# A selective-scan kernel: the softplus chain moved off TensorE, SP's transfers reordered, the diagonals laid in four transfers a half

## The chip, the cores and the metric

The kernel runs on one core of a Trainium2 chip. What is measured is the device time of one execution in microseconds. Engines: TensorE (PE, its weight loads PEld), VectorE (DVE), ScalarE (ACT), GpSimd (POOL), and SyncE (SP), which here only issues transfers.

## The reference, cut to what matters

Input `x` is (32, 96, 56, 56), float32. Layer 0 is a ConvNeXt block on whole images. Layer 1 normalises each channel, applies SiLU, cuts the image into 8 x 8 windows (64 tokens each, 1568 windows in all) and runs a two-dimensional selective scan on each window:

```python
xz = _ln(xh) @ in_proj_w                       # 96 -> 2 * 192
xc, z = jnp.split(xz, 2, axis=-1)
xc = silu(conv3x3_depthwise(xc) + conv_b)      # u
xs = stack([x0, x1, x0[::-1], x1[::-1]])       # 4 directions k: rows, columns, both backwards
dts, Bs, Cs = split(einsum('bkdl,kcd->bkcl', xs, x_proj_w))   # 6, 16, 16 channels
delta = jax.nn.softplus(einsum('bkrl,kdr->bkdl', dts, dt_w) + dt_b)
A = -jnp.exp(A_logs)
# for each of 64 tokens, 192 channels d and 16 states n:
h = h * jnp.exp(delta * A) + (delta * u) * B
y = sum_n(h * C);  y = y + D * u
y = _ln(y0 + y1 + y2 + y3) * silu(z);  out = x + alpha * (h_in + y @ out_proj_w)
```

## The kernel before

Layer 0 and layer 1 run one after the other. The change touches layer 1 alone.

**Tiles and steps.** A tile is 8 windows, 512 tokens; there are NT = 196. A tile has two phases, f = 0 (by rows) and f = 1 (by columns), each with both senses h. The 192 channels are 3 blocks j of 64, or 6 blocks J of 32. A phase has 12 units (J, h) of two steps s, so a tile has 48 steps p. On each engine `body(b)` writes out the 48 steps of tile b in order, and in each step also what is due for the neighbouring tiles b - 1 and b + 1, by tables of step numbers (`S_CEN`, `S_XIN`, `CHAINS`, `DUT`, ...). All engines run their queues in order, and meet through semaphores.

**A step.** TensorE's step p makes the product for step p + 1 (`inputs`, L1098, `dbu`): B lies as a diagonal in the tile `dg`, so that a matmul with the transposed `delta * u` (`du_t`) gives `delta * u * B` for 128 rows (4 groups of states by 32 channels) and 1024 columns. `dbu` has two PSUM buffers, so the product for p + 1 waits for scan p - 1. ScalarE makes the decays `exp(delta * A)` of step p + 4 into `state` (`decays`, L1323, two activations; `state` has 6 slots of one unit). VectorE does the scan of step p (`scan`, L1554). GpSimd multiplies by C (`times_c`, L1015) once in two steps. TensorE sums over the states of step p - 6 (`sum_states`, L1116) into `yb`, and ScalarE copies `yb` out (`y_bank`).

**The bank `pp`.** All other products of the tile share one PSUM bank, `pp`, in the order of the list `PP`: a product waits until the use before it has been read (`free_bank`, `pp_ready`, `pp_read`). Uses: `cen`, `var` (layer norm; VectorE's `normalise` reads `var`), `xin`, `cv` (convolution), `xd` (dts, B and C), `s` (product with dt_w), `m` and `n` (below), `d` (transposes of `delta * u` into `du_t`), `z`, `yf`, `ymean`, `yvar`, `yout`. B's columns go through their own bank `b_t`.

**The softplus chain.** There are six chains a tile, (f, j), at the steps `CHAINS`: (6, 1, 0), (12, 1, 1), (18, 1, 2), (33, 0, 0), (40, 0, 1), (46, 0, 2). With first step c: at c TensorE's `steps_of` (L1185) and ScalarE's |x| into `sp_a`, max(x, 0) into `sp_r`, exp(-|x|) into `sp_y` (L1393 to L1396). At c + 1 ScalarE takes two logarithms, ln(1 + b y) for two b, into `sp_w` and `sp_v` (L1404, L1405). At c + 3 and c + 5 TensorE sums, for one half of the columns each, -|x| and the two weighted logarithms with three matmuls against scaled identities (`exponent`, L1192), and ScalarE takes Exp of the sum into `sp_w` (`small_part`, L1411). At c + 4 in its own list GpSimd adds `sp_r` and `sp_w` to the step size `dd` (`step_size`, L1023) and multiplies by `u` (`times_u`, L1036, L1038).

**SP's queue.** The step sizes go out to DRAM (`dlx`) and come back spread over rows and states (`dl`), four transfers of 256 KB (`both_halves`). B goes out to `dgx` with one line of DRAM for a row (`b_rows_out`) and comes back as diagonals (`diagonals`): row r is read from 16 r elements further back, so its 16 values of B land at its own place, and zeros around them. Each half h takes eight transfers of 16 rows, 256 columns wide. A half may be laid when the phase before has had its last product from it (steps 0 to 3, 8 to 11, 16 to 19 of a phase use h = 0; the others h = 1), and is wanted four steps later. C comes back by `c_rows` into `cc`, `xs` are shifted rows for the convolution, `xa` is the tile's input, and `res` (the same buffer) the base that the output is added to.

Of the kernel before, what the change touches and what calls it, by code (L numbers as in the profile page):

```python
# [7 lines left out]
ALU = mybir.AluOpType  # L8
# [51 lines left out]
SP_B = (0.28829348, 0.93149294)  # L60
SP_P = (0.26548769, 0.45459964)
# [482 lines left out]
N_CONSTS = 37  # L544
PARTS = [(2 * JB, 0), (JB, 2 * JB)]

PP = [("d01", 0), ("m02", 0), ("cen", 1), ("n02", 0), ("var", 1), ("s10", 0), ("xin0", 1), ("d02", 0),
# [17 lines left out]
DIAG_ROWS = 16  # L565
DIAG_PITCH = 512
# [7 lines left out]
def layer1(nc, ln_g, ln_b, in_w, conv_w, conv_b, xproj_w, dt_w, dt_b, A_logs, Ds, on_g, on_b, out_w, alpha,  # L574
           act_d, base_d, cd, out, NT):
    ctx = ExitStack()
    with ctx:
# [6 lines left out]
        def sem(name):  # L584
# [30 lines left out]
        minus = sb("minus", [128, 3, 128])  # L615
# [15 lines left out]
        sp_r = sb("sp_r", [128, 2, TOK])  # L631
        sp_a = sb("sp_a", [128, TOK])
        sp_y = sb("sp_y", [128, TOK])
        sp_w = sb("sp_w", [128, TOK])
        sp_v = sb("sp_v", [128, TOK])
# [20 lines left out]
        b_t = ps("b_t", [128, TOK])  # L656
# [11 lines left out]
        (sp_exp, sp_act, dl_done, hd_done, resets_in) = [  # L668
            sem(n + "_1") for n in "sp_exp sp_act dl_done hd_done resets_in".split()]
# [7 lines left out]
        (bt_ready, bs_done, dbu_ready, da_done, scan_done, hc_done, ysum_done, ye_done) = [  # L677
            sem(n + "_1") for n in "bt_ready bs_done dbu_ready da_done scan_done hc_done ysum_done ye_done".split()]
# [41 lines left out]
        def summed_by(T, f, j):  # L720

            name = f"n{f}{j}"
            return uses_before(T - dict(PP)[name], name)
# [35 lines left out]
        with nc.Block() as block:  # L759

            @block.sync
            def _(sp):
# [96 lines left out]
                def both_halves(T, f, j):  # L859
# [55 lines left out]
                def body(b):  # L915
                    if has(b):
                        diagonals(b, 0, 1)
# [27 lines left out]
                    if has(b + 1):  # L945
                        c_rows(b + 1, 0, 0)
# [6 lines left out]
                    if has(b + 1):  # L953
                        both_halves(b + 1, 0, 1)
# [13 lines left out]
            def _(pool):  # L968
# [5 lines left out]
                for buf, v in ((dt_l, 0.0), (xp_l, 0.0), (out_l, 0.0), (center, -1.0 / C), (mean, 1.0 / C),  # L974
                               (eye3, 0.0), (ident, 0.0), (mask, 0.0), (dg, 0.0), (pick_b, 0.0), (one_row, 0.0), (eps1, LNEPS),
                               (ones, 1.0), (resets, RESET), (minus, 0.0), (xs, 0.0), (yf, 0.0),
                               (zi, 0.0), (mean_y, 1.0 / DN), (skip_l, 0.0)):
                    nc.gpsimd.memset(buf[:], v).then_inc(consts, 1)
                    n += 1
# [8 lines left out]
                for i, weight in enumerate((1.0, *SP_P)):  # L988
                    fill_diag(minus[:, i, :], 0, [[-1, 128]], fill=-weight).then_inc(consts, 1)
                    n += 1  # L990
# [27 lines left out]
                def step_size(T, f, j):  # L1018

                    pool.wait_ge(pp_read, summed_by(T, f, j) + 1)  # L1020
                    if later(chain(T, f, j)):
                        pool.wait_ge(dl_out, chain(T, f, j) * 16)
                    nc.gpsimd.tensor_tensor(dd[:, 0, :], sp_r[:, (f + j) % 2, :], sp_w[:], ALU.add).then_inc(dl_done, 1)  # L1023

# [21 lines left out]
                def body(b):  # L1046
                    for p in range(STEPS1):
                        if has(b):
                            times_c(b, p)
                        for T, f, j in chains_at(b, p, L_U):  # L1050
                            step_size(T, f, j)
# [13 lines left out]
            def _(pe):  # L1065
# [569 lines left out]
```

## Time and profile before

| | |
|---|---|
| time, median of 3 runs | 33,503.62 us (33,483.45 to 33,550.88) |
| the profiled execution's own time | 33,541.96 us |
| its span | 33,540.1 us, 997,521 instructions |
| busy share: TensorE, VectorE, ScalarE, GpSimd | 88%, 73%, 73%, 74% |
| granted TensorE clock, mean | 0.939 of 2.4 GHz |
| transfers | 3,479 MB, mean 104 GB/s |

The profile is of one execution. Layer 0 takes the first tenth of the span, and from there the slices look alike, so one window in the middle stands for all tiles. Where it names a line, it is a line of the kernel above.

### The profile page before, as it was taken

To read this page: it belongs to the slowest core of one execution; us is meant where nothing else is said; L and a number is where in the kernel's file an instruction comes from. 1 tells how busy PE (TensorE), PEld (TensorE's weight loads), DVE (VectorE), ACT (ScalarE), POOL (GpSimd) and SP (SyncE) were. 2 spreads that over 40 slices of the span, in tenths; PEclk is the share of its full clock that TensorE was granted. 3 is DMA by queue.
4 is the path that set the end of the run, shared out by engine and by line. 5 is a ranking of instruction groups with operands and counts; after the bars stand their busy time and mean duration, and the time that the engine had idled before them with its cause. 6 is when DMAs were issued, how large, how long until landed. Compare 5 with 4: busy or idle time off the path is not lost.

```text
span 33540.1 us, 997521 instructions
## 1 busy us (share of the span) xinstructions
PE 29600.9 (88%) x406126; PEld 12427.8 (37%) x406126; DVE 24391.9 (73%) x15375; ACT 24481.2 (73%) x39394; POOL 24873.4 (74%) x7409
## 2 busy tenths in 40 slices
PE   9998888888888888888888888888888888888888
PEld 2332333333333333333333333333333333333333
DVE  7886777777777777777777777777777777777776
ACT  4554777777777777777777777777777777777777
POOL 0000888888888888888888888888888888888887
PEclk9999999999999999999999999999999999999999
DMA  3333555555555555555555555555555555555555
GB/s 84 90 90 75 107 105 105 103 107 106 107 107 105 107 104 108 104 108 105 107 107 107 107 104 107 103 108 104 107 107 106 107 104 107 105 108 105 106 106 97
DMA packets 5791437, 3479.01 MB, mean 104 GB/s; under 512 B 3903360, under 2 KB 5107712, under 8 KB 5766336
## 3 DMA queue, kind: packets, MB, share of 16 engines
q1 hardware_dynamic: 5779408, 3345.25, 51.4%
q8 instruction: 3409, 55.85, 0.7%
q0 software_dynamic: 8560, 77.41, 0.7%
q14 instruction: 60, 0.49, 0.0%
HBM read 2736.75 MB, written 472.59 MB: 96 GB/s over the span
## 4 chain that ended last, share of the span: by engine, by line
PE 42%; issue 19%; POOL 11%; ACT 11%; DMA 5%; SPq 3%; DVE 1%; POOLq 0%; ACTq 0%
PE dbu L1098 15%; POOL state L1015 9%; PE yb L1116 8%; PE pp L1192 8%; ACT state L1323 4%; DMA dg<-dgx 3%; POOL dd L1023 2%; DMA dlx<-dd 2%; SPq L912 2%; PE pp L1165 2%; PE pp L1173 1%; PE pp L1214 1%; PE pp L1221 1%; SPq L868 1%; PE pp L1174 1%
## 5 line engine op out<-in xcount | busy, mean ns | idle before, releaser
L1554 DVE TENSOR_TENSOR_SCAN state<-state,dbu 128x1024 f32<-128x1024 f32 x9408 | 21046.6, 2274 | 8363.0 <-PE dbu L1098 8307.0
L1015 POOL TENSOR_TENSOR state<-state,cc 128x2048 f32<-128x2048 f32 x4704 | 21267.7, 4547 | 1596.5 <-DVE state L1554 1594.8
L1098 PE MATMUL dbu<-dg,du_t 64*32 64x256 f32 x301056 | 10745.7, 398 | 2942.1 <-issue 2179.8
L1323 ACT ACTIVATE state<-dl,a_neg 128x512 f32<-128x512 f32 x18816 | 12347.8, 712 | 24.0 <-PE yb L1116 3.1
L1098 PEld LDWEIGHTS dbu<-dg,du_t 64*32 64x32 f32 x301056 | 4968.7, 109 | 9376.8 <-issue 8275.1
L1116 PE MATMUL yb<-state,mask 128*32 128x512 f32 x37632 | 5454.6, 654 | 6.4 <-POOL state L1015 5.2
L1023 POOL TENSOR_TENSOR dd<-sp_r,sp_w 128x512 f32<-128x512 f32 x1176 | 1501.3, 1277 | 3735.6 <-ACT sp_w L1411 3735.6
L1411 ACT ACTIVATE sp_w<-pp 128x256 f32<-128x256 f32 x2352 | 901.1, 383 | 4138.6 <-PE pp L1192 4135.0
L230 POOL DMA_DIRECT2D act_d<-acted x32 | 16.2, 507 | 3071.3 <-DVE mixed L501 2782.4
L1192 PE MATMUL pp<-sp_a,minus 128*128 128x256 f32 x4704 | 1800.4, 467 | 200.1 <-ACT zi L1385 167.8
L446 DVE SCALAR_TENSOR_TENSOR acc<-image,cw_v,acc 96x432 f32<-96x432 f32 (+2 forms) x2912 | 1687.5, 646 | 0.0
L263 PE MATMUL conv_p<-shifted,cw 128*32 128x424 f32 (+3 forms) x12096 | 1608.6, 531 | 0.4 <-DVE b1g L415 0.4
L1116 PEld LDWEIGHTS yb<-state,mask 128*32 128x32 f32 x37632 | 764.4, 111 | 2147.6 <-issue 1882.3
L1192 PE MATMUL pp<-sp_w,minus 128*128 128x256 f32 x4704 | 1507.0, 404 | 0.0
L1192 PE MATMUL pp<-sp_v,minus 128*128 128x256 f32 x4704 | 1472.8, 396 | 0.0
L1427 ACT ACTIVATE ye<-yb 128x512 f32<-128x512 f32 x1176 | 692.4, 589 | 1017.7 <-PE yb L1116 1017.7
L1192 PEld LDWEIGHTS pp<-sp_a,minus 128*128 128x128 f32 x4704 | 763.7, 204 | 1687.9 <-issue 1655.3
L1185 PE MATMUL pp<-xd,dt_l 128*128 128x512 f32 x2352 | 1325.1, 645 | 2.5 <-ACT xd L1376 1.5
L1192 PEld LDWEIGHTS pp<-sp_w,minus 128*128 128x128 f32 x4704 | 977.6, 208 | 160.0
L1165 PE MATMUL pp<-xs,cw 96*32 96x448 f32 (+1 forms) x7056 | 1004.9, 561 | 12.7 <-DMA xs<-ye 9.1
L1192 PEld LDWEIGHTS pp<-sp_v,minus 128*128 128x128 f32 x4704 | 951.8, 202 | 149.9
L1347 ACT ACTIVATE ye<-pp,cbias 64x512 f32<-64x512 f32 x588 | 401.3, 682 | 824.9 <-PE pp L1165 822.4
(175 smaller groups left out, 27041.2 us busy)
## 6 DMA issues: line engine op xcount, KB each, us to landing
dl<-dlx SPq DMA_DIRECT2D x4704, 256.0 KB, 4.6
cc<-cd SPq DMA_DIRECT2D x3136, 256.0 KB, 5.9
dg<-dgx SPq DMA_DIRECT2D x6272, 64.0 KB, 4.5
dlx<-dd SPq DMA_DIRECT2D x1176, 252.0 KB, 3.3
shifted<-in_x SPq DMA_DIRECT2D x384, 392.0 KB, 12.6
xs<-ye SPq DMA_DIRECT2D x1176, 112.0 KB, 4.3
xs<-ye SPq DMA_DIRECT2D x588, 128.0 KB, 3.4
image<-in_x SPq DMA_DIRECT2D x32, 1176.0 KB, 24.3
```

What stands on the lines that cost most here:

```text
L263: last = nc.tensor.matmul(dst[:, :, lo:hi], cw[:, cb * PCOLS + w, :], src.rearrange("p (i j) -> p i j", j=W)[:, :, lo + e:hi + e], start=t ...
L446: nc.vector.scalar_tensor_tensor(dst, src, weight, dst, ALU.mult, ALU.add).then_inc(tap_done, 1)
L1015: nc.gpsimd.tensor_tensor(its, its, cc[:, h, :, :].rearrange("p s x -> p (s x)"), ALU.mult).then_inc(hc_done, 1)
L1023: nc.gpsimd.tensor_tensor(dd[:, 0, :], sp_r[:, (f + j) % 2, :], sp_w[:], ALU.add).then_inc(dl_done, 1)
L1098: last = nc.tensor.matmul(dst.rearrange("p m t -> p t m"), du_t[its, j, col:col + JC], by_time[:, :, MG * g:MG * g + MG], start=True, stop ...
L1116: last = nc.tensor.matmul(bank[JC * m:JC * m + JC, :].rearrange("p (k q t) -> p k q t", k=2, t=WPX), mask[:], src[:, ::-1, ::-1, ::-1] if ...
L1165: last = nc.tensor.matmul(windows(pp[32 * q:32 * q + 32, :])[:, :, :, a:c], cw[:, 3 * cb + d, :], windows(xs[:, 2 * (cb % 3) + cb // 3, :] ...
L1185: nc.tensor.matmul(pp[:], dt_l[:, f, j, :], xd[:, f, :], start=True, stop=True).then_inc(pp_ready, 1)
L1192: last = nc.tensor.matmul(pp[:, cols], minus[:, i, :], part[:, cols], start=i == 0, stop=i == 2)
L1323: nc.scalar.activation(state[:, slot, :, m * WPX:m * WPX + WPX].rearrange("p (q k) t -> p q k t", k=2), by_place(dl[:, J // 2, 2 * h + J % ...
L1411: nc.scalar.activation(sp_w[:, cols], pp[:, cols], ACT.Exp).then_inc(pp_read, 1)
L1554: nc.vector.tensor_tensor_scan(its, its, dbu[p % 2][:], 0.0, ALU.mult, ALU.add).then_inc(scan_done, 1)
```

## The change

Softplus is computed with another formula: with y = exp(-|x|), log(1 + y) is taken as y * (LOG_BASE + exp(-LOG_POWER * ln((y + LOG_SHIFT)^2 + LOG_CONST) + LOG_GAIN)). ScalarE does Square, Ln and Exp, VectorE the product with y and the sum with max(x, 0). TensorE's six matmuls a chain go. The product with dt_w gets a bank of its own, `sp_p`, in the place of `b_t`; the intermediate Exp goes there too, and VectorE works on it there. B's columns now go through `pp`. `CHAINS` and `DUT` move the last two chains from steps 40 and 46 to 37 and 43, and `cen`, `var`, `normalise` and `xin0` some steps later. On SP the transfer to `dlx` (`steps_out`) is separated from those to `dl`, and the order is new. `DIAG_ROWS` goes from 16 to 32, with `wide = DIAG_ROWS * NS`, so that each row of `dg` is written 512 columns wide.

```diff
-PP = [("d01", 0), ("m02", 0), ("cen", 1), ("n02", 0), ("var", 1), ("s10", 0), ("xin0", 1), ("d02", 0),
-      ("m10", 0), ("n10", 0), ("s11", 0), ("xin1", 1), ("d10", 0), ("m11", 0), ("n11", 0), ("s12", 0),
-      ("yf1", -1), ("d11", 0), ("m12", 0), ("cv0", 1), ("n12", 0), ("cv1", 1), ("ymean", -1), ("d12", 0),
-      ("yvar", -1), ("xd0", 1), ("s00", 1), ("xd1", 1), ("m00", 1), ("n00", 1), ("yout", -1), ("s01", 1),
-      ("d00", 1), ("z0", 1), ("m01", 1), ("z1", 1), ("n01", 1), ("s02", 1), ("yf0", 0)]
-
-S_CEN, S_VAR, S_NORM = 2, 4, 6
+PP = [("cen", 1), ("b1", 0), ("var", 1), ("d02", 0), ("xin0", 1), ("xin1", 1), ("d10", 0), ("yf1", -1), ("d11", 0),
+      ("cv0", 1), ("cv1", 1), ("ymean", -1), ("d12", 0), ("yvar", -1), ("xd0", 1), ("xd1", 1), ("b0", 1),
+      ("yout", -1), ("d00", 1), ("z0", 1), ("z1", 1), ("d01", 1), ("yf0", 0)]
+
+S_CEN, S_VAR, S_NORM = 4, 7, 9
...
-S_XIN, S_CONV, S_SILU, S_XD, S_Z = [7, 13], [22, 25], 26, [32, 34], [43, 44]
-
-CHAINS = [(6, 1, 0), (12, 1, 1), (18, 1, 2), (33, 0, 0), (40, 0, 1), (46, 0, 2)]
-DUT = {0: (0, 0, 1), 8: (0, 0, 2), 14: (0, 1, 0), 20: (0, 1, 1), 28: (0, 1, 2), 42: (1, 0, 0)}
-L_LOG, L_SUMS, L_U = 1, (3, 5), 4
-SUM_COLS = TOK // 2
+S_XIN, S_CONV, S_SILU, S_XD, S_Z = [10, 13], [22, 25], 26, [32, 34], [43, 44]
+
+CHAINS = [(6, 1, 0), (12, 1, 1), (18, 1, 2), (33, 0, 0), (37, 0, 1), (43, 0, 2)]
+DUT = {8: (0, 0, 2), 14: (0, 1, 0), 20: (0, 1, 1), 28: (0, 1, 2), 40: (1, 0, 0), 46: (1, 0, 1)}
+L_SQUARE, L_LOG, L_POWER, L_TIMES, L_STEP, L_U = 1, 1, 2, 3, 4, 4
...
-DIAG_ROWS = 16
-DIAG_PITCH = 512
+DIAG_ROWS = 32
+DIAG_PITCH = 528
...
-        b_t = ps("b_t", [128, TOK])
+        sp_p = ps("sp_p", [128, TOK])
...
                     if has(b):
-                        diagonals(b, 0, 1)
                         c_rows(b, 0, 1)
                     if has(b - 1):
                         load_base(b)
                     if has(b):
-                        both_halves(b, 0, 2)
+                        b_rows_out(b, 1)
+                        steps_out(b, 1, 0)
                         both_halves(b, 1, 0)
-                        b_rows_out(b, 1)
                     if has(b + 1):
                         shift_rows(b)
                     if has(b):
+                        steps_out(b, 1, 1)
                         both_halves(b, 1, 1)
                         diagonals(b, 1, 0)
                         c_rows(b, 1, 0)
+                        steps_out(b, 1, 2)
+                        diagonals(b, 1, 1)
                         both_halves(b, 1, 2)
-                        diagonals(b, 1, 1)
                         c_rows(b, 1, 1)
                     if has(b + 1):
                         c_out(b, 0)
                         c_out(b, 1)
                         b_rows_out(b + 1, 0)
+                        steps_out(b + 1, 0, 0)
                         both_halves(b + 1, 0, 0)
+                        steps_out(b + 1, 0, 1)
+                        both_halves(b + 1, 0, 1)
                     if has(b - 1):
                         store(b, 0)
                     if has(b + 1):
                         diagonals(b + 1, 0, 0)
+                        c_rows(b + 1, 0, 0)
                     if has(b - 1):
                         store(b, 1)
                     if has(b + 1):
-                        c_rows(b + 1, 0, 0)
+                        diagonals(b + 1, 0, 1)
+                        steps_out(b + 1, 0, 2)
+                        both_halves(b + 1, 0, 2)
...
-                    if has(b + 1):
-                        both_halves(b + 1, 0, 1)
...
-                def exponent(b, T, f, j, half):
-                    free_bank(b, f"{'mn'[half]}{f}{j}")
-                    pe.wait_ge(sp_act, chain(T, f, j) + 1)
-                    cols = slice(SUM_COLS * half, SUM_COLS * half + SUM_COLS)
-                    for i, part in enumerate((sp_a, sp_w, sp_v)):
-                        last = nc.tensor.matmul(pp[:, cols], minus[:, i, :], part[:, cols], start=i == 0, stop=i == 2)
-                    last.then_inc(pp_ready, 1)
+                def steps_of(T, f, j):
+
+                    c = chain(T, f, j)
+                    if later(c):
+                        pe.wait_ge(dl_done, c)
...
+                    nc.tensor.matmul(sp_p[:], dt_l[:, f, j, :], xd[:, f, :], start=True, stop=True).then_inc(sp_due, 1)
...
+                def shifted_square(T, f, j):
+                    act.wait_ge(sp_exp, chain(T, f, j) + 1)
+                    nc.scalar.activation(sp_a[:], sp_y[:], ACT.Square, bias=log_bias[:, 0:1]).then_inc(sp_sq, 1)
+
+                def logarithm(T, f, j):
+                    act.wait_ge(sp_sq, chain(T, f, j) + 1)
+                    nc.scalar.activation(sp_a[:], sp_a[:], ACT.Ln, bias=log_bias[:, 1:2]).then_inc(sp_ln, 1)
+
+                def power(T, f, j):
+                    act.wait_ge(sp_ln, chain(T, f, j) + 1)
+                    nc.scalar.activation(sp_p[:], sp_a[:], ACT.Exp, scale=-LOG_POWER, bias=log_bias[:, 2:3]).then_inc(sp_act, 1)
...
                 def body(b):
                     for p in range(STEPS1):
+                        for T, f, j in chains_at(b, p, L_SQUARE):
+                            shifted_square(T, f, j)
+                        for T, f, j in chains_at(b, p, L_POWER):
+                            power(T, f, j)
                         if p < STEPS1 - AHEAD and has(b):
                             decays(b, p + AHEAD)
...
+                def small_part(T, f, j):
+                    dve.wait_ge(sp_act, chain(T, f, j) + 1)
+                    nc.vector.scalar_tensor_tensor(sp_p[:], sp_p[:], LOG_BASE, sp_y[:], ALU.add, ALU.mult).then_inc(sp_mul, 1)
+
+                def step_size(T, f, j):
+
+                    c = chain(T, f, j)
+                    dve.wait_ge(sp_mul, c + 1)
+                    if later(c):
+                        dve.wait_ge(dl_out, c * 16)
+                        dve.wait_ge(hd_done, c)
+                    nc.vector.tensor_tensor(dd[:, 0, :], sp_p[:], sp_r[:], ALU.add).then_inc(dl_done, 1)
```

Both VectorE functions stand at the head of their step, ahead of `normalise` and the scan. In ScalarE's step the logarithm stands after the other work and ahead of `gate_silu` (S_ZSILU = 38), as the logarithms did before.

## Rows read from the trace of the kernel before

**Rows 1.** The page: its span, and two lines of the transfers.

```profile
span 33540.1 us, 997521 instructions
...
dl<-dlx SPq DMA_DIRECT2D x4704, 256.0 KB, 4.6
...
dg<-dgx SPq DMA_DIRECT2D x6272, 64.0 KB, 4.5
```

**Rows 2.** Busy us by engine (PE, PEld, DVE, ACT, POOL), granted clock, DMA share, GB/s.

```profile
10000.00:25000.00 15000.00, 13193.88 (x194068) 5675.79 (x194047) 10813.31 (x5263) 11320.68 (x18505) 12327.20 (x3605) 0.94 0.55 106
20066.00:20080.00 14.00, 12.79 (x190) 5.54 (x194) 11.75 (x7) 12.76 (x21) 12.30 (x3) 1.00 0.06 10
20050.00:20056.00 6.00, 2.96 (x40) 0.96 (x40) 0.75 (x1) 1.91 (x3) 4.78 (x2) 0.53 1.15 200
```

**Rows 3.** Groups of instructions in 10000 to 25000 us.

```profile
L1015 POOL TENSOR_TENSOR state<-state,cc 128x2048 f32<-128x2048 f32 x2340 | 10579.5, 4547 | 787.7 <-DVE state L1554 786.9
L1554 DVE TENSOR_TENSOR_SCAN state<-state,dbu 128x1024 f32<-128x1024 f32 x4677 | 10463.6, 2274 | 4118.7 <-PE dbu L1098 4087.1 <-ACT state L1323 12.2
...
L1023 POOL TENSOR_TENSOR dd<-sp_r,sp_w 128x512 f32<-128x512 f32 x584 | 745.5, 1277 | 1792.6 <-ACT sp_w L1411 1792.6
...
L1411 ACT ACTIVATE sp_w<-pp 128x256 f32<-128x256 f32 x1168 | 447.5, 383 | 2044.0 <-PE pp L1192 2042.2
L1404 ACT ACTIVATE sp_w<-sp_y,ones 128x512 f32<-128x512 f32 x584 | 415.9, 712 | 2.4
...
L1396 ACT ACTIVATE sp_y<-sp_a 128x512 f32<-128x512 f32 x583 | 367.6, 631 | 18.5
...
L1563 DVE TENSOR_TENSOR yf<-yf,pp 128x512 f32<-128x512 f32 x196 | 123.3, 670 | 0.0
...
L1575 DVE SCALAR_TENSOR_TENSOR xa<-pp,alp,xa 96x512 f32<-96x512 f32 x97 | 72.5, 747 | 42.7 <-PE pp L1229 42.7
```

**Rows 4.** Waits in 10000 to 25000 us: total, times, longest.

```profile
PE dbu L1098 <- issue: 1062.4, 204, 8.1
PE dbu L1098 <- DMA dg<-dgx: 319.7, 92, 5.2
...
DVE state L1554 <- PE dbu L1098: 4087.1, 2159, 9.0
```

**Rows 5.** TensorE in order of time: start us, us, what, and the idle time before.

```profile
20012.80 0.70 PE L1192 MATMUL pp<-sp_a,minus 128*128 128x256 f32 x2
...
20014.29 1.09 PE L1098 MATMUL dbu<-dg,du_t 64*32 64x256 f32 x32
20015.31 1.13 PE L1185 MATMUL pp<-xd,dt_l 128*128 128x512 f32 x2
20016.37 1.09 PE L1098 MATMUL dbu<-dg,du_t 64*32 64x256 f32 x32
...
20053.04 1.96 PE L1098 MATMUL dbu<-dg,du_t 64*32 64x256 f32 x32 [6.30 <-issue]
```

**Rows 6.** SP in order of time.

```profile
20039.69 0.57 SPq L863 DMA_DIRECT2D dlx<-dd  x1
20043.23 1.73 SPq L868 DMA_DIRECT2D dl<-dlx  x4
20045.06 3.65 SPq L912 DMA_DIRECT2D dg<-dgx  x8
```

**Rows 7.** ScalarE in order of time: a chain's three activations, and `gate_silu`.

```profile
20001.39 0.60 ACT L1393 ACTIVATE sp_a<-pp 128x512 f32<-128x512 f32 x1
...
20003.04 1.32 ACT L1323 ACTIVATE state<-dl,a_neg 128x512 f32<-128x512 f32 x2
...
20087.01 1.28 ACT L1365 ACT_TABLE_LOAD   x1
...
20090.67 1.33 ACT L1323 ACTIVATE state<-dl,a_neg 128x512 f32<-128x512 f32 x2
```

**Rows 8.** VectorE in order of time: four scans without a gap.

```profile
20149.90 8.86 DVE L1554 TENSOR_TENSOR_SCAN state<-state,dbu 128x1024 f32<-128x1024 f32 x4 [0.88 <-PE dbu L1098]
```

More of the change, by code:

```diff
@@ L58 @@
 A_LEAST = 1e-20
-SP_B = (0.28829348, 0.93149294)
-SP_P = (0.26548769, 0.45459964)
+LOG_SHIFT = 1.30152351
+LOG_CONST = -0.10026328
+LOG_POWER = 0.28699351
+LOG_GAIN = 0.19829831
+LOG_BASE = -0.06667085
 NSLOT = 6
@@ L718, in turned_by, with picked_by @@
             return uses_before(T - dict(PP)[name], name)
-        def summed_by(T, f, j):
-            name = f"n{f}{j}"
+        def picked_by(T, f):
+            name = f"b{f}"
             return uses_before(T - dict(PP)[name], name)
@@ L975, in _ @@
                                (eye3, 0.0), (ident, 0.0), (mask, 0.0), (dg, 0.0), (pick_b, 0.0), (one_row, 0.0), (eps1, LNEPS),
-                               (ones, 1.0), (resets, RESET), (minus, 0.0), (xs, 0.0), (yf, 0.0),
+                               (ones, 1.0), (resets, RESET), (xs, 0.0), (yf, 0.0),
                                (zi, 0.0), (mean_y, 1.0 / DN), (skip_l, 0.0)):
                     nc.gpsimd.memset(buf[:], v).then_inc(consts, 1)
+                    n += 1
+                for i, v in enumerate((LOG_SHIFT, LOG_CONST, LOG_GAIN)):
+                    nc.gpsimd.memset(log_bias[:, i:i + 1], v).then_inc(consts, 1)
                     n += 1
@@ L1016, in times_c @@
                                             ALU.mult).then_inc(hc_done, 1)
[L1018 to L1023, printed above, removed]
                 def times_u(T, f, j):
@@ L1257, in front @@
                             y_whole(b, b + back, part)
-                    for _, f, j in chains_at(b, p, 0):
-                        steps_of(b, f, j)
-                    for half in range(2):
-                        for T, f, j in chains_at(b, p, L_SUMS[half]):
-                            exponent(b, T, f, j, half)
+                    for T, f, j in chains_at(b, p, 0):
+                        steps_of(T, f, j)
                     if p in DUT:
@@ L1386, in gate_in @@
                                          bias=zbias[0:rows, part:part + 1]).then_inc(pp_read, 1)
-                def softplus(b, f, j):
-                    c = chain(b + 1 - f, f, j)
-                    use = uses_before(b, f"s{f}{j}")
-                    act.wait_ge(pp_ready, use + 1)
-                    nc.scalar.activation(sp_a[:], pp[:], ACT.Abs)
-                    nc.scalar.activation(sp_r[:, (f + j) % 2, :], pp[:], ACT.Relu).then_inc(pp_read, 1)
-                    act.wait_ge(pp_read, use + 1)
-                    nc.scalar.activation(sp_y[:], sp_a[:], ACT.Exp, scale=-1.0).then_inc(sp_exp, 1)
@@ L1398, in logarithms, with softplus @@
-                def logarithms(T, f, j):
-                    c = chain(T, f, j)
-                    act.wait_ge(sp_exp, c + 1)
-                    if later(c):
-                        act.wait_ge(dl_done, c)
-                    nc.scalar.activation(sp_w[:], sp_y[:], ACT.Ln, scale=SP_B[0], bias=ones[:, 0:1])
-                    nc.scalar.activation(sp_v[:], sp_y[:], ACT.Ln, scale=SP_B[1], bias=ones[:, 0:1]).then_inc(sp_act, 1)
-                def small_part(b, T, f, j, half):
-                    act.wait_ge(pp_ready, uses_before(b, f"{'mn'[half]}{f}{j}") + 1)
-                    cols = slice(SUM_COLS * half, SUM_COLS * half + SUM_COLS)
-                    nc.scalar.activation(sp_w[:, cols], pp[:, cols], ACT.Exp).then_inc(pp_read, 1)
+                def softplus(T, f, j):
+                    c = chain(T, f, j)
+                    act.wait_ge(sp_due, c + 1)
+                    nc.scalar.activation(sp_a[:], sp_p[:], ACT.Abs)
+                    nc.scalar.activation(sp_r[:], sp_p[:], ACT.Relu).then_inc(sp_rel, 1)
+                    act.wait_ge(sp_rel, c + 1)
+                    nc.scalar.activation(sp_y[:], sp_a[:], ACT.Exp, scale=-1.0).then_inc(sp_exp, 1)
@@ L1470, in body @@
                             decays(b + 1, p + AHEAD - STEPS1)
-                        if p - 1 in S_BT:
-                            f = S_BT[p - 1]
-                            if has(b + 1 - f):
-                                b_rows(b + 1 - f, f)
                         if p in S_YF:
@@ L1493, in body @@
                                 gate_in(b, S_Z.index(p))
-                        for _, f, j in chains_at(b, p, 0):
-                            softplus(b, f, j)
-                        for half in range(2):
-                            for T, f, j in chains_at(b, p, L_SUMS[half]):
-                                small_part(b, T, f, j, half)
+                        for T, f, j in chains_at(b, p, 0):
+                            softplus(T, f, j)
                         if p in DUT:
@@ L1502, in body @@
                                 inputs_turned(b, b + ahead, f, j)
+                        if p in S_BT:
+                            f = S_BT[p]
+                            if has(b + 1 - f):
+                                b_rows(b + 1 - f, f)
                         for f in range(2):
@@ L1508, in body @@
                         for T, f, j in chains_at(b, p, L_LOG):
-                            logarithms(T, f, j)
+                            logarithm(T, f, j)
                         if has(b - 1):
@@ L1579, in body @@
                     for p in range(STEPS1):
+                        for T, f, j in chains_at(b, p, L_TIMES):
+                            small_part(T, f, j)
+                        for T, f, j in chains_at(b, p, L_STEP):
+                            step_size(T, f, j)
                         if has(b + 1) and p == S_NORM:
```

49 lines of the change are left out of this document (21 added, 28 removed).

## The prediction

> **What bounds the kernel now.** The page gives a span of 33,540 us [rows 1]. I then read the stretches. The window from 10000 to 25000 us [rows 2] is all of one kind, the second layer, and the groups of instructions in it give the scale: GpSimd's 2340 multiplications there, 24 a tile [rows 3], make 97.5 tiles, so a tile takes 15000 / 97.5 = 153.85 us, and 196 of them are nine tenths of the span. Per tile the busy times are TensorE 135.3, GpSimd 126.4, ScalarE 116.1 and VectorE 110.9 us [rows 2]. The next view is the waits: VectorE waits 41.9 us a tile for TensorE's `dbu`, and TensorE itself waits 10.9 us for something the profile cannot name ("issue") and 3.3 us for the transfer of `dg` [rows 4]. Both are one thing. TensorE stands 6.30 us before the `dbu` products at 20053.04 [rows 5], and SP issues the eight `dg` transfers of that half from 20045.06 to 20048.71, which with 4.5 us to landing [rows 1, 6] is 53.1. SP could not issue them earlier, because the transfer of the step sizes stands ahead of them and waits for its operand at 20039.69, and then for its own round trip until 20043.23 [rows 6]. So a tile is about 135 us of TensorE's work, 14.2 us of late diagonals, and some 4 us of small waits. TensorE is the bound, and SP's order comes second.
>
> **What comes off TensorE.** The sums at L1192 are twelve groups of three a tile. One group moves the next product back by 14.29 - 12.80 = 1.49 us [rows 5], so twelve are 17.9 us. That is the low end; where the clock is at 1.2 GHz they take up to twice that, and I take 20 us. TensorE's work becomes about 115 us a tile. The `b` columns only change banks. Laying the diagonals: four transfers of 256 KB a half instead of eight of 64 KB. The nearest row is `dl`, which is four of 256 KB and lands in 4.6 us against 4.5 [rows 1], while eight issues take 3.65 us and four 1.73 [rows 6]; so a half is ready about 2 us sooner if the engines are free. It moves 2 MB more a tile: 106 GB/s x 153.85 us = 16.3 MB becomes 18.4 MB, which at the 200 GB/s of a saturated stretch [rows 2] is 92 us of transfer. DMA is not the bound, but bursts queue. SP's new order issues the second half's diagonals before the wait on the round trip, and the step size comes from VectorE, which isn't backlogged as GpSimd is. Following SP through a tile with these durations: the half wanted at p = 28 is issued once `cc` is (2.8 us after VectorE's step 22 begins), waits for nothing else, queues behind that `cc` and is there some 11 us after that beginning; TensorE wants it 11.6 us after. The half wanted at p = 24 comes 0.7 us late, behind `dl`; the two for the next tile come 1 and 3 us early. The 14.2 us fall to about 1, which TensorE's lead of one product absorbs; I charge nothing.
>
> **What goes to the other engines.** GpSimd loses six additions of 1.28 us [rows 3] and stands at 126.4 - 7.7 = 118.7 us. ScalarE loses per chain two logarithms of 0.71 and two exponentials of 0.38 us [rows 3], and gains a Square, a Ln and an Exp: within 0.63 to 0.71 us each by its neighbours, 1.9 for 2.2, so about 115 us. VectorE gains per chain one scalar_tensor_tensor and one tensor_tensor on PSUM; the nearest rows are 747 and 670 ns [rows 3], together 8.5 us a tile. Its scans follow each other at (8.86 - 2.27) / 3 = 2.2 us [rows 3, 8], 48 x 2.2 = 105.6, and its other work is 110.9 - 107.3 = 3.6. So VectorE needs 117.7 us without a wait. Four engines now lie between 115 and 119 us, and what decides is how their waits interlock.
>
> **The new wait.** The step size is now made in one line of dependent work: TensorE's product at step p, three activations on ScalarE, Square and Ln in its step p+1, Exp at the start of its p+2, and VectorE's two instructions at the head of p+3 and p+4, ahead of the scan. VectorE's queue is in order, so a late Exp holds the scan, and everything behind it. TensorE can't be early: its step p starts with the `dbu` product for p+1, which waits for scan p-1, so it starts when VectorE's step p starts. VectorE then has three scans, 6.6 us. Against that, for the chain at p = 12: dbu product 1.02, the chain's product 1.06 [rows 5], 0.1 to ScalarE, three activations 1.65 [rows 7], Square 0.55, two decays 1.24, the `xi` copy 0.6, Ln 0.6, Exp 0.6 and 0.1: 7.6 us. VectorE stands 1.0. The other chains have more ScalarE and TensorE work in their two steps:
> - p = 6: ScalarE's `var` pair (1.3) waits for a product that stands behind `b` (1.0) and the sum of states (1.3). Ready at 9.3 against 7.2 (VectorE also has `normalise`): 2.1.
> - p = 18: behind the `yf` product (1.8): 8.1 against 6.6: 1.5.
> - p = 33: behind the second `xd` (2.0 on TensorE, 1.4 on ScalarE): 9.3: 2.7.
> - p = 37: `gate_silu` with its two table loads stands in ScalarE's step 38 between Ln and Exp, 90.67 - 87.01 = 3.66 us [rows 7]. Ready at 11.7 against 7.2: 4.5.
> - p = 43: behind `z0` and `z1`: 10.1 against 6.6: 3.5.
>
> The sum is 15.3 us a tile. Also the squares of `y` come behind the Silu at p = 26, and the variance's way TensorE, ScalarE, VectorE at p = 30 to 32 then makes VectorE stand about 1.9 us. Last, TensorE stands some 6 us at p = 40, since `d00` needs the bank that VectorE frees at 41 behind the late Exp. After such a stand the clock was at 1.2 GHz: 0.53 of full in 20050 to 20056 [rows 2], with a product of 32 taking 1.96 us instead of 1.09 [rows 5]. That falls on steps 41 to 43, which are dense: 3 us, between 0 (no fall) and 6 (twice such a place).
>
> Sum: 117.7 + 15.3 + 1.9 + 3 = 137.9 us a tile. That is 15.95 less than 153.85, and over 196 tiles 3,126 us. The profiled execution took 33,542 us, 38 above the median of the three runs; so 33,542 - 3,126 = 30,416, and beside the median 30,380. I say 30,400. The first layer isn't touched.
>
> **Rivals.**
> - *The engines' totals decide.* The waits above overlap or are shorter than I made them, and a tile takes VectorE's or GpSimd's 118 to 119 us and 5 of interlocking: 124 us, 196 x 29.85 = 5,850 saved, 27,700 us. For it: before, ScalarE and VectorE have much idle time, and a delay at one place can be made up elsewhere. Against it: TensorE's lead over VectorE is one step, so VectorE can't catch up a stand. 14 in 100.
> - *The diagonals stay late.* With 1 MB instead of 0.5 a half behind `dl`, `xs` or `cc` in the same queue, at 200 GB/s each MB ahead costs 5 us. All of 14.2 us back: 152.1 us a tile, 33,200; half of it 145 us, 31,800. For it: at 20050 to 20056 the queue is saturated (share 1.15) while TensorE stands. 16 in 100 for 31,800 and above.
> - *The clock falls for good (slower).* TensorE, busy 115 of 138 us with gaps at many steps, could sit at 1.2 GHz for much of a tile. Its work at full clock is about 110 us; at share s of it at half speed it needs 110 x (1 + s) and, with the 20 us of stands, reaches 153.85 at s = 0.22 where no stand is filled, and 0.40 where all are. Against it: the stretch 20066 to 20080 has 1.2 us of gaps in 14 and the clock stays 1.00 [rows 2]; the fall in 20050 to 20056 came after a stand of 6.3. 6 in 100, with 33,600 and above. Beside it, in a sentence that the rest can do without: the Trainium skill (TensorE: Matmul & The Clock Gate, "A second HAM failure mode: psum-queue depth-cycling") says that frequent short idle spells between groups of matmuls, from cycling through PSUM banks, can make the clock go back and forth; by that rule this rival would be the likely one, by rows 2 the gaps of this size leave the clock alone, and the sum goes by the rows.
> - *TensorE was not the bound.* Then nothing moves, 33,500. VectorE's 41.9 us of waiting for `dbu` speak against it: 2 in 100.
>
> **How the numbers follow.** Mine holds 62 in 100, with its own range of 28,900 to 31,800 us (130 to 145 us a tile: the stands from half to one and a half of my sum). The whole range takes in part of the first two rivals: 28,400 to 32,000. About 0.2% is what a measurement of this kernel can tell from no change. Faster 0.92, same 0.02, slower 0.06.
>
> **What would show it.** In the profile after: no L1192, and TensorE's busy time 110 to 118 us a tile; its waits for `dg` under 3 us a tile; a new wait of VectorE's first softplus instruction for ScalarE's Exp, 10 to 17 us a tile, longest at the chain of step 37; GpSimd near 119 us busy. If that wait is under 5 us, the first rival holds. If "issue" before `dbu` is still 10 us, the second. If the granted clock is under 0.85, the third.

## The result

The changed kernel is slower, by 0.7%. Its median of six runs is 33,755 us against 33,497 for the kernel before; the ratio is 1.0072, with a 95% interval of 1.0059 to 1.0085. On another chip it was 1.0069 (1.0053 to 1.0086). The forecast was 30,400 us, with a range of 28,400 to 32,000.

The first view of the profile after is the window from 10000 to 25000 us again, with the columns of [rows 2]:

```profile
10000.00:25000.00 15000.00, 11886.00 (x185589) 4508.41 (x185589) 11384.18 (x6378) 11291.25 (x17785) 11520.29 (x2996) 0.90 0.60 119
```

GpSimd makes 2321 multiplications in it, so 96.7 tiles: a tile takes 155.1 us instead of 153.85. TensorE's work fell, from 135.3 to 122.9 us a tile, but its clock fell too, from 0.94 to 0.90. GpSimd has 119.1, as forecast. VectorE's groups (as in [rows 3]) and the waits (as in [rows 4]) of the same window show where the time is:

```profile
L1542 DVE TENSOR_TENSOR_SCAN state<-state,dbu 128x1024 f32<-128x1024 f32 x4639 | 10385.8, 2273 | 1747.4 <-PE dbu L1096 1733.6
...
L1546 DVE SCALAR_TENSOR_TENSOR sp_p<-sp_p,sp_y 128x512 f32<-128x512 f32 x579 | 405.2, 700 | 1697.7 <-ACT sp_p L1398 1697.7
...
L1555 DVE TENSOR_TENSOR dd<-sp_p,sp_r 128x512 f32<-128x512 f32 x579 | 384.8, 665 | 0.0
```

```profile
DVE yf L1570 <- ACT pp L1434: 168.7, 97, 1.9
...
PE pp L1193 <- DVE xa L1576: 685.4, 96, 7.1
PE pp L1141 <- DMA xa<-act_d: 374.3, 85, 6.7
...
PE dbu L1096 <- issue: 126.0, 96, 4.8
...
PE dbu L1096 <- DMA dg<-dgx: 31.6, 21, 3.7
```

Per tile VectorE waits 17.6 us for the Exp, 17.9 for `dbu` (41.9 before) and 1.7 for the scale of `y`. With 117.7 of its own work that is 154.9 of the 155.1: VectorE's work and its waits now make up the whole tile. The 14.2 us of TensorE's waiting for diagonals [rows 4] have gone, to (126.0 + 31.6) / 96.7 = 1.6. In their place stand TensorE's wait for the tile's input `xa`, 3.9 us, and its wait at `d00` for the bank that VectorE frees late, 7.1 us a tile.

VectorE in order of time from step 36 to the next tile's step 11, with its idle times:

```profile
20037.65 0.70 DVE L1546 SCALAR_TENSOR_TENSOR sp_p<-sp_p,sp_y 128x512 f32<-128x512 f32 x1 [4.07 <-ACT sp_p L1398]
...
20047.87 2.29 DVE L1542 TENSOR_TENSOR_SCAN state<-state,dbu 128x1024 f32<-128x1024 f32 x1 [2.38 <-PE dbu L1096]
20055.29 0.70 DVE L1546 SCALAR_TENSOR_TENSOR sp_p<-sp_p,sp_y 128x512 f32<-128x512 f32 x1 [5.14 <-ACT sp_p L1398]
...
20062.76 2.29 DVE L1542 TENSOR_TENSOR_SCAN state<-state,dbu 128x1024 f32<-128x1024 f32 x1 [1.15 <-PE dbu L1096]
...
20075.39 0.70 DVE L1546 SCALAR_TENSOR_TENSOR sp_p<-sp_p,sp_y 128x512 f32<-128x512 f32 x1 [2.59 <-ACT sp_p L1398]
...
20086.33 6.64 DVE L1542 TENSOR_TENSOR_SCAN state<-state,dbu 128x1024 f32<-128x1024 f32 x3 [3.10 <-PE dbu L1096]
...
20104.51 4.50 DVE L1542 TENSOR_TENSOR_SCAN state<-state,dbu 128x1024 f32<-128x1024 f32 x2 [6.29 <-PE dbu L1096]
...
20114.36 0.70 DVE L1546 SCALAR_TENSOR_TENSOR sp_p<-sp_p,sp_y 128x512 f32<-128x512 f32 x1 [2.46 <-ACT sp_p L1398]
...
20122.65 8.82 DVE L1542 TENSOR_TENSOR_SCAN state<-state,dbu 128x1024 f32<-128x1024 f32 x4 [1.38 <-PE dbu L1096]
```

Read it in pairs: behind each of these waits for the Exp comes a wait for `dbu`. TensorE in order of time shows what it does there:

```profile
20040.68 1.96 PE L1096 MATMUL dbu<-dg,du_t 64*32 64x256 f32 x32 [2.38 <-DVE state L1542]
20042.57 1.93 PE L1114 MATMUL yb<-state,mask 128*32 128x512 f32 x8
20044.44 2.08 PE L1187 MATMUL sp_p<-xd,dt_l 128*128 128x512 f32 x2
20046.44 2.02 PE L1096 MATMUL dbu<-dg,du_t 64*32 64x256 f32 x64
...
20059.47 1.12 PE L1193 MATMUL pp<-ident,dd 128*128 128x128 f32 x4 [7.10 <-DVE xa L1576]
20060.51 1.96 PE L1096 MATMUL dbu<-dg,du_t 64*32 64x256 f32 x32
...
20078.53 1.96 PE L1096 MATMUL dbu<-dg,du_t 64*32 64x256 f32 x32 [3.67 <-DVE state L1542]
...
20100.32 2.02 PE L1141 MATMUL pp<-xa,center 96*96 96x512 f32 x2 [4.66 <-DMA xa<-act_d]
```

While VectorE stands, TensorE stands, and its next matmuls take 1.96 us a step instead of 1.09 [rows 5], the lower of its two clock levels (1.2 and 2.4 GHz). At the first place this is enough to explain the wait: from 20040.68 to 20046.44 three groups take 5.76 us, where the same three take 3.08 at the higher level (20026.83 to 20029.91 in this trace). VectorE's wait is 2.38. The 6.29 us at 20104.51 are another matter. They begin at SP:

```profile
20069.86 1.83 SPq L913 DMA_DIRECT2D dg<-dgx  x4
20072.30 1.78 SPq L892 DMA_DIRECT2D cc<-cd  x4
20074.60 7.96 SPq L839 DMA_DIRECT2D out<-xa  x4
20082.67 3.43 SPq L913 DMA_DIRECT2D dg<-dgx  x4
20086.22 0.54 SPq L861 DMA_DIRECT2D dlx<-dd  x1
20091.69 1.74 SPq L870 DMA_DIRECT2D dl<-dlx  x4
20093.73 0.34 SPq L812 DMA_DIRECT2D xa<-act_d  x1
```

The four small stores hold SP for 7.96 us, behind two groups of 1 MB. Then SP waits from 20086.76 to 20091.69 for the round trip of a step size, and the tile's input is issued last.

### The profile page after: what moved, and what is told of

Its sections match the earlier page's. It is cut to its first block, busy times and chain, and to the rows that moved or that the text cites. A ratio compares the mean times of both kernels' runs of the same rounds, so it can differ in the third digit from the quotient of the medians.

```text
span 33738.2 us, 957804 instructions
## 1 busy us (share of the span) xinstructions
PE 27203.1 (81%) x392014; PEld 10158.4 (30%) x392014; DVE 25726.0 (76%) x17727; ACT 24599.7 (73%) x38218; POOL 23437.2 (69%) x6232
## 4 chain that ended last, share of the span: by engine, by line
POOL 28%; issue 25%; DMA 14%; SPq 9%; PE 8%; ACT 4%; DVE 2%; POOLq 0%; ACTq 0%; DVEq 0%
POOL state L1021 25%; DMA cc<-cd 9%; DMA dlx<-dd 4%; PE dbu L1096 3%; SPq L839 3%; SPq L892 2%; PE yb L1114 2%; DVE state L1542 1%; SPq L913 1%; POOL dd L1035 1%; SPq L870 1%; ACT state L1314 1%; POOL yf L1043 1%; POOL dd L1037 1%; DMA xa<-act_d 1%
## 5 line engine op out<-in xcount | busy, mean ns | idle before, releaser
L1096 PE MATMUL dbu<-dg,du_t 64*32 64x256 f32 x301056 | 11309.2, 411 | 2937.0 <-DVE state L1542 2566.0
L1114 PE MATMUL yb<-state,mask 128*32 128x512 f32 x37632 | 5706.5, 682 | 44.0 <-issue 35.8
L1546 DVE SCALAR_TENSOR_TENSOR sp_p<-sp_p,sp_y 128x512 f32<-128x512 f32 x1176 | 823.0, 700 | 3499.8 <-ACT sp_p L1398 3499.8
L1193 PE MATMUL pp<-ident,dd 128*128 128x128 f32 x4704 | 930.6, 330 | 2053.1 <-DVE xa L1576 1384.1
L1383 ACT ACTIVATE sp_a<-sp_p 128x512 f32<-128x512 f32 x1176 | 703.2, 598 | 1140.0 <-PE sp_p L1187 1135.3
L1187 PE MATMUL sp_p<-xd,dt_l 128*128 128x512 f32 x2352 | 1397.0, 678 | 2.9 <-ACT xd L1367 1.5
L1193 PEld LDWEIGHTS pp<-ident,dd 128*128 128x128 f32 x4704 | 592.2, 162 | 2578.8 <-DVE xa L1576 1477.3
L1406 ACT ACTIVATE du_t<-pp 128x512 f32<-128x512 f32 x1176 | 686.1, 583 | 724.0 <-PE pp L1193 724.0
L1160 PE MATMUL pp<-xs,cw 96*32 96x448 f32 (+1 forms) x7056 | 1039.2, 568 | 16.9 <-DMA xs<-ye 9.7
L1141 PE MATMUL pp<-xa,center 96*96 96x512 f32 x392 | 380.5, 1073 | 730.4 <-DMA xa<-act_d 730.4
L1037 POOL TENSOR_TENSOR dd<-dd,u 128x512 f32<-128x512 f32 x588 | 905.3, 1540 | 0.0
```

What stands on the lines that cost most here:

```text
L1037: nc.gpsimd.tensor_tensor(windows(dd[:, 1, :]), windows(dd[:, 0, :]), turned(u[:, j, :]), ALU.mult).then_inc(hd_done, 1)
L1096: last = nc.tensor.matmul(dst.rearrange("p m t -> p t m"), du_t[its, j, col:col + JC], by_time[:, :, MG * g:MG * g + MG], start=True, stop ...
L1114: last = nc.tensor.matmul(bank[JC * m:JC * m + JC, :].rearrange("p (k q t) -> p k q t", k=2, t=WPX), mask[:], src[:, ::-1, ::-1, ::-1] if ...
L1160: last = nc.tensor.matmul(windows(pp[32 * q:32 * q + 32, :])[:, :, :, a:c], cw[:, 3 * cb + d, :], windows(xs[:, 2 * (cb % 3) + cb // 3, :] ...
L1187: nc.tensor.matmul(sp_p[:], dt_l[:, f, j, :], xd[:, f, :], start=True, stop=True).then_inc(sp_due, 1)
L1193: last = nc.tensor.transpose(pp[:, 128 * blk:128 * blk + 128], block_of(dd[:, 1, :], blk), ident[:])
```

## The experiments

Each is timed against the kernel before on the same chip. "A tile" below is a difference of ratios times 33,500 / 196, and the changed kernel counts as 1.0070. In the expectations, theory C (the chain) puts the time down to VectorE's waits for the late Exp and TensorE's lower clock behind them, and theory Q (the queue) to SP's transfers.

**One edit each to the changed kernel.** The four kernels of this group are `a1` to `a4`. On their chip the kernel before took 33,698 us. So that their times can be held against the expectations, which were reckoned from 33,497 us, the times given for them are the ratio times that.

```diff
-DIAG_ROWS = 32
-DIAG_PITCH = 528
+DIAG_ROWS = 16
+DIAG_PITCH = 512
```

> The changed kernel with the diagonals laid by eight transfers of 16 rows a half again (16 x 256 columns, pitch 512), all else as changed. Theory Q (the transfer queue): the doubled bytes of the diagonals (512 KB to 1 MB a half) hold up what SP issues behind them, the second store (7.96 us of issue instead of 2.84), the step sizes and the tile's input, so TensorE's wait for xa (374 us in 96.7 tiles, 3.9 a tile) and the half-speed stretch behind it go: a tile falls by 5 to 9 us from 155.1, the time to 32,000 to 32,800 us. Theory C (the chain): VectorE's waits for the late Exp and TensorE at half speed behind them make the time, and the size of the diagonals is nearly nothing: 33,400 to 33,900 us, with the same 17 to 18 us a tile of waiting for Exp.

Ratio 0.9935 (0.9919 to 0.9952), 33,279 us: 2.3 us a tile, between the two theories. The size costs something, but the wait for `xa`, which theory Q saw going, stayed (354 us in the window against 374). So the size is not what makes the input late.

```diff
                         diagonals(b + 1, 0, 1)
-                        steps_out(b + 1, 0, 2)
-                        both_halves(b + 1, 0, 2)
                     if has(b + 2):
...
                         load_act(b + 2)
+                    if has(b + 1):
+                        steps_out(b + 1, 0, 2)
+                        both_halves(b + 1, 0, 2)
```

> The changed kernel with the tile's input (load_act) issued ahead of the last step size's two transfers instead of behind them, in the profile some 7 us earlier. Theory Q: TensorE's wait for xa (3.9 us a tile, and VectorE's 6.3 behind it) goes and the time falls by 4 to 7 us a tile, to 32,400 to 33,000 us. Theory C: what is taken away here comes back as waiting at the next chain (step 6), less than 2 us a tile is gained: 33,350 to 33,750 us.

Ratio 0.9795 (0.9779 to 0.9812), 32,810 us, as theory Q had it: 4.7 us a tile, and TensorE's wait for `xa` is gone. SP's order puts the input behind a wait for a step size and its round trip; that alone costs this much.

```diff
-S_ZSILU = 38
+S_ZSILU = 39
```

> The changed kernel with the gate's Silu and its two table loads (3.66 us of ScalarE) one step later, behind the Exp of the chain of step 37 instead of ahead of it. Theory C: VectorE's wait there falls from 5.1 to about 1.5 us and TensorE's 7.1 us stand at step 40 to about 3.5, so 3.5 to 7 us a tile, 32,400 to 33,050 us. Theory Q: SP's queue is next behind this place (step sizes, store, diagonals), it is transfer-bound there, and under 1.5 us a tile is gained: 33,450 to 33,750 us.

Ratio 0.9848 (0.9831 to 0.9864), 32,988 us, as theory C had it: 3.8 us a tile. The wait for the Exp falls to 1380 us in the window (14.0 a tile), and TensorE's stand at `d00` halves, from 7.1 to 3.5.

```diff
-L_SQUARE, L_LOG, L_POWER, L_TIMES, L_STEP, L_U = 1, 1, 2, 3, 4, 4
+L_SQUARE, L_LOG, L_POWER, L_TIMES, L_STEP, L_U = 1, 1, 2, 4, 5, 5
```

> The changed kernel with VectorE's two softplus instructions and GpSimd's product one step later (steps 4 and 5 after the chain's first instead of 3 and 4). Theory C: the 17.5 us a tile that VectorE waits for Exp fall to under 4, and the half-speed stretches behind them go with it: a tile falls by 12 to 22 us, 29,400 to 31,400 us. Theory Q: the step sizes leave a step later, SP's transfers come later still, and TensorE waits for xa, dg and cc instead: not faster than 33,000 us.

Ratio 0.9714 (0.9698 to 0.9730), 32,539 us: 6.1 us a tile, outside both ranges. It is half of what theory C asked for, and more than theory Q allowed. The wait for the Exp fell from 17.6 to 4.4 us a tile, but those for `dbu` rose from 17.9 to 25.0 (99.9 tiles):

```profile
DVE state L1542 <- PE dbu L1096: 2500.6, 1733, 12.3
DVE sp_p L1546 <- ACT sp_p L1398: 441.5, 300, 3.0
...
PE dbu L1096 <- DMA dg<-dgx: 920.2, 262, 7.7
PE pp L1141 <- DMA xa<-act_d: 447.0, 90, 7.1
```

As soon as the chain lets go, SP's queue holds the tile. Both causes are at work, one behind the other.

**The changed kernel itself, on the chip of the next three.**

> The changed kernel itself, unaltered, on the chip of the runs beside it. Both theories: 1.006 to 1.009 of the kernel before, and a profile with 17 to 18 us a tile of VectorE's waiting for Exp and 3 to 5 us a tile of TensorE's waiting for xa.

Ratio 1.0069 (1.0053 to 1.0086), with 17.6 and 3.8 us a tile of these two waits, as expected.

**All four edits at once.**

> The changed kernel with all four edits at once: 16-row diagonals, the tile's input issued earlier, the gate's Silu a step later, VectorE's softplus instructions a step later. Against the changed kernel they gave 2.3, 4.7, 3.8 and 6.1 us a tile singly, 16.9 in sum. Theory C (late Exp, and half speed behind it) and theory Q (SP's queue) are two separate causes if it gives 13 us a tile or more, so 30,300 to 31,300 us; if they are the same wait seen at two places, it gives no more than the largest two, 32,000 to 32,700 us. By theory Q what is left is waiting for dg, over 5 us a tile.

Ratio 0.9145 (0.9126 to 0.9163), 30,675 us: 15.8 us a tile against 16.9 for the four singly. So they are two causes and not one wait seen twice. TensorE's wait for `dg` is 4.7 us a tile, just under the 5 expected.

**And the diagonals ahead of dl, C's rows ahead of a round trip.**

```diff
-                    if has(b):
-                        c_rows(b, 0, 1)
...
                         steps_out(b, 1, 1)
+                        diagonals(b, 1, 0)
                         both_halves(b, 1, 1)
-                        diagonals(b, 1, 0)
...
-                        both_halves(b + 1, 0, 1)
...
                         diagonals(b + 1, 0, 0)
+                        both_halves(b + 1, 0, 1)
...
                         steps_out(b + 1, 0, 2)
+                        c_rows(b + 1, 0, 1)
                         both_halves(b + 1, 0, 2)
```

> As the kernel with all four edits, and SP issues the diagonals of each half ahead of the step sizes' way back (dl) behind which they stood (step 24 and the next tile's first half), and the rows of C for the next tile's second half ahead of a wait for a round trip. Theory Q: TensorE's waits for dg fall under 3 us a tile and GpSimd's for cc under 2, another 4 to 8 us a tile, 29,000 to 30,500 us. Theory C: the order is worth under 1 us a tile, within 0.6% of the kernel with four edits.

Ratio 0.8893 (0.8876 to 0.8910), 29,853 us: another 4.3 us a tile, and the fastest kernel of this study. Its waits for `dg` (3.5 us a tile) and `cc` (7.4) did not fall as far as expected. Its window (110.9 tiles), two of VectorE's waits, and TensorE at two places:

```profile
10000.00:25000.00 15000.00, 12774.35 (x212900) 4992.09 (x212906) 13000.28 (x7319) 12885.68 (x20405) 13214.69 (x3438) 0.97 0.60 121
```

```profile
DVE state L1542 <- PE dbu L1096: 1474.8, 1405, 9.9
...
DVE sp_p L1546 <- ACT sp_p L1398: 181.3, 222, 1.0
```

```profile
20096.47 1.67 PE L1201 MATMUL pp<-ye,mask 128*32 128x512 f32 x8 [1.88 <-ACT du_t L1406]
...
20107.98 1.96 PE L1096 MATMUL dbu<-dg,du_t 64*32 64x256 f32 x32 [3.07 <-DMA dg<-dgx]
```

**The kernel before, SP's order alone.** `steps_out` is separated from `both_halves`, and in three places the diagonals stand between them.

```diff
-                        diagonals(b, 0, 1)
...
+                        steps_out(b, 1, 2)
+                        diagonals(b, 1, 1)
                         both_halves(b, 1, 2)
-                        diagonals(b, 1, 1)
...
+                        steps_out(b + 1, 0, 1)
+                        diagonals(b + 1, 0, 1)
                         both_halves(b + 1, 0, 1)
```

> The kernel before, with its softplus on TensorE and its 16-row diagonals, where SP alone is changed: the transfer to dlx is issued by itself, and the diagonals go ahead of the step sizes' way back. The record's reckoning: the 14.2 us a tile of waiting for dg fall to 4 to 7, and with them some half speed, so 8 to 12 us a tile, 31,200 to 32,100 us. Rival: the wait is for the step size itself (SP stands ahead of it all the same), and under 3 us a tile is gained, over 32,900 us.

Ratio 0.9025 (0.9010 to 0.9040), 30,271 us: 16.7 us a tile, more than the 8 to 12 expected and than the 14.2 of waits. TensorE's two waits at `dbu` fall to 1.0 us a tile, and its clock rises, so that its busy time falls from 135.3 to 129.8 (109.0 tiles). Its window, with the columns of [rows 2]:

```profile
10000.00:25000.00 15000.00, 14150.96 (x217168) 6180.86 (x217164) 12091.18 (x5889) 12648.79 (x20719) 13802.75 (x4034) 0.99 0.59 119
```

TensorE is busy 94% of it at 0.99 of its clock. So a better order by itself is worth 10% with the old softplus. It is not quite the order of the change, which was not run with the old softplus. On the same chip the fastest kernel, with the new softplus, has 0.8893, only 2.3 us a tile less.

**The kernel before, the size of the diagonals alone** (the diff of `a1` turned round, on the kernel before).

> The kernel before with one part of the change alone: the diagonals laid by four transfers of 32 rows a half. By the record: each half is ready about 2 us sooner after SP reaches it, TensorE waits for dg 14.2 us a tile in three places, so up to 4 to 6 us a tile are gained, 32,300 to 32,900 us. Theory Q (1 MB a half instead of 0.5 queues on the engines, at 200 GB/s 2.6 us more a half): the same or slower, 33,400 to 34,500 us.

Ratio 1.0369 (1.0352 to 1.0386), 34,703 us: 6.3 us a tile lost, outside both expectations, and beyond the slower one (34,500). TensorE's two waits at `dbu` [rows 4] rise from 14.2 to (1354.3 + 528.7) / 93.8 = 20.1 us a tile. SP and TensorE in order of time, at the place of [rows 5, 6]:

```profile
20020.93 1.73 SPq L868 DMA_DIRECT2D dl<-dlx  x4
20022.76 1.80 SPq L912 DMA_DIRECT2D dg<-dgx  x4
```

```profile
20032.65 1.96 PE L1098 MATMUL dbu<-dg,du_t 64*32 64x256 f32 x32 [8.34 <-issue]
```

From the first issue to TensorE's start are 9.9 us; with eight small transfers they were 53.04 - 45.06 = 8.0 [rows 5, 6]. SP is done sooner, the bytes come later: 6.7 us from issue to landing instead of 4.5 [rows 1]. The rows of 512 columns and the pitch of 528 come with the added bytes; no run has one without the other.

**The fastest kernel with 32 rows.**

> The kernel with four edits and the new order (29,853 us, 0.889 of before), with 32-row diagonals again. Theory Q: the bytes cost again what they cost in the changed kernel, 1 to 4 us a tile, 30,050 to 30,650 us, as longer issues of the stores and later dg. Rival: with the right order the size is hidden, within 0.3% of 29,853.

Ratio 0.9162 (0.9139 to 0.9185), 30,688 us. On this chip `c4` below, as fast as the kernel at 0.889, has 0.8909; the difference is 4.3 us a tile, at the upper end of what theory Q expected. None of the three orders in which it was tried hides the larger size.

**The good order and 16 rows, the chain timed as the change has it.**

> The changed kernel with SP's order and 16-row diagonals of the kernel at 0.889, but VectorE's softplus instructions and the gate's Silu where the change put them. Theory C (the late Exp and the half speed behind it): VectorE waits 15 to 18 us a tile for Exp as in the changed kernel, and the time is 10 to 14 us a tile over the kernel at 0.889: 0.95 to 0.975 of before, 31,800 to 32,700 us. Rival (the order is all): under 4 us a tile over it, under 30,700 us.

Ratio 0.9846 (0.9817 to 0.9874), 32,994 us: 16.3 us a tile over the fastest kernel, more than the 10 to 14 expected. VectorE's waits in the window (99.2 tiles):

```profile
DVE sp_p L1546 <- ACT sp_p L1398: 1807.7, 594, 8.0
DVE state L1542 <- PE dbu L1096: 1331.6, 1021, 7.7
DVE yf L1570 <- ACT pp L1434: 186.6, 99, 1.9
```

The first two are 18.2 and 13.4 us a tile. This kernel differs from the fastest one (`b2`) by the edits of `a3` and `a4` alone. There the two waits are 1.6 and 13.3, so the late Exp by itself makes up about the whole of the 16.3 us. In the changed kernel the same two edits gave 3.8 and 6.1; SP's queue hid the rest. It also works the other way: SP's order and the size together gain 3.8 us a tile while the Exp is late (1.0070 against 0.9846), less than the 2.3 and 4.7 of `a1` and `a2`, and less than `a2` alone. Against the old softplus under a similar order (0.9025), the new chain so timed is 14 us a tile slower; that difference also holds the moved chains and the new order of the bank `pp`.

**The second store ahead.** On the fastest kernel, `store(b, 1)` directly behind `store(b, 0)`.

> The kernel at 0.889, with the second store of the output issued directly behind the first instead of behind the diagonals, dl and C's rows, where its four issues took 8.3 us. Theory Q: the second half of the next tile's diagonals goes out some 5 us sooner, TensorE's 3.5 us a tile of waiting for dg and the half speed behind them go: 2 to 5 us a tile, 28,900 to 29,500 us. Rival: the first half's diagonals are now late instead, 29,750 to 30,400 us.

Ratio 0.8909 (0.8894 to 0.8924): no gain. The eight stores are issued in 6.34 us now, against 3.90 and 8.31 for the two groups before, but the wait for `dg` is 4.9 us a tile instead of 3.5, as the rival said.

## Why the prediction was wrong

**What bounded the kernel before: right.** TensorE's work and late diagonals. The size was low: a kernel without the lateness (`b3`) gains 16.7 us a tile, not 14.2, since the clock rises too.

**What comes off TensorE: partly right.** The work was to be 115 us a tile. It is 122.9 in the changed kernel, and 12,774 / 110.9 = 115.2 in the fastest one, which gives TensorE the same work at a clock of 0.97. The 7.7 us between them go with the lower clock, not with work. The forecast of 115 is met in the fastest kernel with the help of its clock: the old work is 129.8 at a clock of 0.99 (`b3`), so the work that came off is 14.6 us or a little more, not 20.

**The diagonals: wrong in the price.** I took `dl`'s row for the four transfers of 256 KB and charged the added 2 MB a tile nothing. Alone the size costs 6.3 us a tile in the kernel before, 2.3 in the changed one, 4.3 in the fastest. The mean load is no measure: 119 GB/s against 200 in a saturated stretch says there is room, but the transfers come in bursts: at one place of `c1` the half is there 9.9 us after SP's first issue instead of 8.0.

**SP's order: half right.** The waits for `dg` went as forecast, 1.6 us a tile. But the working follows only the diagonals through the queue. The tile's input, behind a step size's round trip in the same queue, has no term in the sum and so stood at nothing without a reason; the single edit that takes it out from there gives 4.7 us a tile (`a2`).

**The late Exp: right.** The sum said 15.3 us a tile, the profile has 17.6, and at the chain of step 37 it has 5.14 for 4.5. (Its terms for p = 12 add up to 7.5 and not 7.6, and the landing of `dg` before is 53.2 and not 53.1; neither changes anything.) TensorE's stand at `d00` was to be 6 us and is 7.1.

**VectorE's waits for `dbu`: the step that failed most.** I charged 3 us a tile for the lower clock, at one place, and let all other waits for `dbu` vanish in TensorE's lead. They are 17.9 us a tile. In the changed kernel's timeline above they follow the stands of four of the chains. With SP's queue nearly out of the way (`c3`, where TensorE's two waits at `dbu` are 2.1 us a tile and that for `xa` is gone) they are still 13.4. In the fastest kernel they are 13.3 as well, without those stands; there the longest ones follow TensorE's waits at `yf0` and for `dg` (1.88 and 3.07 us in the rows above). So in no kernel with the new softplus does TensorE, with only one product of lead, give VectorE its 117.7 us bare, and the floor I added the waits to was some 10 us too low. How much of the 13.4 is the clock and how much is the interlocking isn't separated by any run; TensorE's clock wasn't varied by itself.

**The sum.** 137.9 us forecast, 155.1 measured, so 17.2 more. By VectorE's rows its own work is 117.7 for 117.7, the Exp 17.6 for 15.3, the wait on the variance's way (`yf`) 1.7 for 1.9, and the waits for `dbu` 17.9 for 3. Of what was missed there, the single edits give back 4.7 for the late input and 2.3 for the size, but both with the new order only 3.8 (`c3`). That leaves 8 to 11 us that no run puts down to one cause.

None of the rivals holds by its own sign. The Exp wait is not under 5 us, "issue" before `dbu` is 1.3 us a tile and not 10, and the rival that ends slower, whose time fits, named a clock under 0.85, where the trace has 0.90. Beside it stands the rule of the Trainium skill (TensorE: Matmul & The Clock Gate, "A second HAM failure mode: psum-queue depth-cycling"), by which frequent short waits make the clock go back and forth. That it goes back and forth, the trace bears out. From 20000 to 20160 the falls come behind stands of 2.38 to 7.10 us, and behind two pairs of shorter waits for a scan (0.84 and 1.08 us, 1.46 and 1.68); a single gap of 1.83 us, in a stretch of 19 us with 2.9 of gaps (20000 to 20019), left it at 1.00.

The range left the miss out because it let only the size of the stands go wrong, and the rivals came one at a time.

## What to carry to other kernels

Work taken off the bounding engine isn't saved if it is replaced by a dependent line whose last link stands at the head of an in-order queue: compare the line's latency with the steps it is given, and move its consumer back a step before anything else. Issue a transfer that an engine waits for ahead of every wait that isn't its own; here this alone was worth 10%. Test the parts of a change singly, and again together: a better order of SP alone gains 16.7 us a tile with the old softplus and, even with the smaller diagonals, 3.8 behind the late Exp, and the two edits that mend the late Exp gain 3.8 and 6.1 in the changed kernel but 16.3 once SP's order is right. The 0.7% of the whole showed nothing of it.

## What had not been expected of the hardware

An issue on SP isn't of fixed length: in the changed kernel one store of 24 KB took SP 0.32 us at the least, and up to 4.7 us, in the group of four that follows two groups of 1 MB. The second group of stores took 2.84 us in the kernel before, 4.80 with the smaller diagonals (`a1`), 7.96 in the changed kernel and 8.31 in the fastest, where it also stands behind `dg`, `dl` and `cc`. A row from a quiet stretch doesn't hold there. And the kernel before itself ran at medians of 33,497, 33,698, 33,542 and 33,474 us on the four occasions it was timed, 0.7% apart, so only ratios on one chip compare.
